# Cross-attention and FFN on eight cores: five weight chunks and four inputs move into the ordered program of the sync engine, under a new order

## The chip, the cores and the metric

The kernel runs on all 8 cores of one Trainium2 chip, with the same program on each core and one eighth of the batch. The metric is the device time of the slowest core in microseconds (us), the median over several runs. The profile is that of one further execution, on its slowest core (core 4).

## The reference

```python
x = x + xattn(layernorm(x), ctx, Wq, bq, Wk, bk, Wv, bv, Wo, bo)   # x, ctx: (64, 64, 256)
x = x + ffn(layernorm(x), w_gate, w_up, w_down)
# xattn: q, k, v = W @ . + b over the 64 channels; 8 heads of 8 channels, 256 positions;
#        rope on the first 4 channels of q and k; softmax(q k^T / sqrt(8)) v; Wo, bo
# ffn:   silu(gate) * up, then down; every input and every weight is rounded to a small
#        block format (blocks of 32, shared power of two) before its product
```

Each core has 8 batches, taken as 4 pairs of 2 batches (128 rows of 64 channels by 256 positions).

## The kernel before

**The work of a pair.** Normalise x (statistics on VectorE, scaling on GpSimd), project q and k and their rotated copies (TensorE, `project_qk`, two halves), rotate them (`first_rotation` on VectorE for pair 0, `rope` on GpSimd for the others), cut q and k into three bf16 parts, and lay the parts out as stacks by DMA: for pair 0 straight from the tile `parts_sb` (`load_first_tiles`, half of them issued by the sync engine, half by ScalarE), for the others through a scratch tensor in HBM (`parts_out`, then `load_stack`). Then, for each of 8 heads of a batch, `scores` (two matmuls, L548) and their row maximum `head_max` (VectorE, L865). There are 64 of each in all. When a batch's 8 maxima are there, `cut_max` cuts them into parts, `turn_max` turns them, `load_max` brings them into the stack, and `scores_t` (one matmul, L562, 64 in all) gives the transposed scores minus the maximum. `exp` (ScalarE, L720) and `pv` (L574, 32 steps of 4 matmuls) follow. Then come the division by the sums (`turn_out`, `invert`, `divide`, `turn_back`), `project_out`, the residual and the second norm. The FFN of the pair follows: round x, `gate_up`, silu, round, `turn_iq`, `down`, `finish`.

**The weights of the FFN** come as six chunks of 512 KB (two each of gate, up, down). Each is rounded in steps on three engines: `w_amax` (VectorE, L1045), `w_power` and `w_inverse` (VectorE, L1050, L1055), `w_scaled` (GpSimd, L1194), `w_anchor` (ScalarE, L804; then a clamp on VectorE, L1063), `w_add` (VectorE, L399), `w_subtract` (GpSimd, L1203), a second clamp (VectorE, L1066, `w_round` with an odd index), `w_quant` (GpSimd, L1208). Then `turn_weights` transposes them on TensorE.

**What sets the order.** Every engine runs a loop `for step in range(STEPS)`, and the table `AT` gives for each stage the steps at which its instances are issued. The table is a list of numbers, written out. Each engine runs its instructions strictly in this order; between engines there are only the waits on semaphores in the functions. `scores` number n waits until n-1 maxima are done, as there are two banks for scores. The bank M2 is passed between many small users with `take`, which waits until the user before has read it out.

**The sync engine's program** first issues, in fixed order and ahead of its loop: x of pair 0, the q and k weights, ctx 0, the tables, weight chunk 0, the v and output weights, x 1, ctx 1, weight chunks 1 to 3, x 2, ctx 2, x 3, ctx 3, a row of ones, and chunks 4 and 5. The loop then issues the stacks, the maxima and the stores.

Of the kernel before, what the change touches and what calls it, by code (L numbers as in the profile page):

```python
# [68 lines left out]
CHUNKS = 6  # L69
# [21 lines left out]
    "project_qk": (3, 4, 13, 15, 31, 34, 53, 58),
    "project_v": (18, 20, 127, 173),
    "turn_max": (49, 64, 85, 114, 138, 163, 196, 220),
    "turn_out": (117, 170, 228, 261),
    "turn_back": (133, 183, 237, 267),
    "project_out": (146, 193, 240, 270),
    "turn_xq": (199, 233, 269, 288),
    "gate_up": (201, 202, 215, 221, 239, 245, 247, 251, 271, 273, 276, 277, 289, 290, 294, 295),
    "turn_iq": (246, 254, 272, 275, 297, 298, 309, 310),
    "down": (262, 278, 304, 311),  # L100
    "turn_weights": (97, 120, 177, 188, 250, 257),
# [1207 lines left out]
```

## Time and profile before

| | us |
|---|---|
| median of 3 runs | 139.5 (138.93 to 139.85) |
| the profiled execution, its own time | 140.0 |
| its span, first to last instruction of core 4 | 137.3 |
| spans of the 8 cores in it | 135.9 to 137.3 |

The profile's span is shorter than the execution's time by 2.7 us, which lie around the instructions. Busy times on core 4: TensorE 100.6 us (73% of the span), VectorE 114.4 (83%), ScalarE 81.9 (60%), GpSimd 81.7 (59%). In tables of stretches PEclk is the granted TensorE clock: 1.00 is 2.4 GHz, 0.50 is 1.2 GHz. In the timeline a bracket gives the idle time of the engine just before the row and what ended it; "x2" means that two instructions are merged into one row.

### The profile page before, as it was taken

What the parts mean: (1) busy time and instruction counts of PE and PEld (TensorE: products, weight loads), DVE (VectorE), ACT (ScalarE), POOL (GpSimd) and SP (SyncE); (2) the same over time, 40 slices, a digit from 0 to 9 for tenths busy, and PEclk for the clock granted to TensorE, in tenths of its full rate; (3) what the DMA queues carried; (4) which work ended last, traced back from release to release, by engine and by line L of the source; (5) the groups of instructions that cost most, each with busy time, mean ns of one, the idle gap of its engine ahead of it and who ended that gap; (6) DMA issues with size and microseconds to landing.
All of it is one profiled execution on the core that took longest, in us unless ns stands there. A gap on an engine that the chain in (4) does not pass through costs nothing.

```text
span 137.3 us, 2261 instructions; the slowest of 8 cores (135.9 to 137.3 us)
## 1 busy us (share of the span) xinstructions
PE 100.6 (73%) x700; PEld 51.2 (37%) x704; DVE 114.4 (83%) x265; ACT 81.9 (60%) x154; POOL 81.7 (59%) x73
## 2 busy tenths in 40 slices
PE   0081780954797789899999999798999848457652
PEld 0070660621162233346543565332443523213330
DVE  5609987399899999999999999998889487999911
ACT  4022640843249978888998998769799624124130
POOL 7504168898969948967919791482478357074000
PEclk9999555599559999999999999999999999985555
DMA  4899965327435833039131200000000010010011
GB/s 113 149 296 331 322 221 96 65 30 148 110 77 163 172 75 106 0 94 230 41 108 33 85 5 0 4 5 2 4 2 0 5 38 0 0 38 0 0 41 38
DMA packets 12931, 11.15 MB, mean 81 GB/s; under 512 B 1387, under 2 KB 11243, under 8 KB 12919
## 3 DMA queue, kind: packets, MB, share of 16 engines
q1 hardware_dynamic: 12023, 10.62, 29.1%
q10 hardware_dynamic: 896, 0.39, 1.7%
q8 instruction: 5, 0.08, 0.3%
q14 instruction: 7, 0.06, 0.1%
HBM read 7.21 MB, written 2.88 MB: 74 GB/s over the span
## 4 chain that ended last, share of the span: by engine, by line
PE 40%; DVE 29%; DMA 10%; ACT 8%; issue 7%; SPq 3%; POOL 1%; DVEq 0%; POOLq 0%
DVE nm L865 11%; PE ps L574 10%; PE ps L562 8%; PE ps L548 8%; DMA x_in<-in_x 6%; DMA k_stack<-parts_sb 4%; PE ps L619 3%; ACT probs L720 3%; PE ps L650 2%; PE ps L633 2%; DVE w_raw L399 2%; DVE w_am L1045 2%; PE ps L668 1%; ACT iq_t L756 1%; PE ps L590 1%
## 5 line engine op out<-in xcount | busy, mean ns | idle before, releaser
L865 DVE TENSOR_REDUCE nm<-ps 128x2 f32<-128x512 f32 x64 | 41.5, 682 | 4.4 <-PE ps L548 4.0
L720 ACT ACTIVATE probs<-ps 128x512 f32<-128x512 f32 x64 | 36.2, 602 | 5.3 <-PE ps L562 3.7
L548 PE MATMUL ps<-k_stack,q_stack 96*128 96x256 bf16 x128 | 25.0, 293 | 9.5 <-DVE nm L865 5.2
L562 PE MATMUL ps<-q_stack,k_stack 99*128 99x512 bf16 x64 | 22.5, 387 | 0.8 <-ACT probs L720 0.5
L574 PE MATMUL ps<-probs,v_sb 128*32 128x256 f32 x256 | 19.2, 389 | 0.0
L548 PEld LDWEIGHTS ps<-k_stack,q_stack 96*128 96x128 bf16 x128 | 10.1, 101 | 23.2 <-DVE nm L865 9.6
L1203 POOL TENSOR_TENSOR w_r<-w_raw,w_anchor 128x1024 bf16<-128x1024 f32 x6 | 12.8, 2130 | 10.0 <-DVE w_raw L399 10.0
L590 PE MATMUL ps<-xn,w_attn_sb 128*128 128x256 f32 x16 | 8.1, 601 | 11.0 <-POOL xn L1149 11.0
L1194 POOL TENSOR_TENSOR w_raw<-w_raw,w_inv 128x1024 f32<-128x1024 f32 x6 | 12.6, 2096 | 2.1 <-DVE w_inv L1055 2.0
L405 POOL TENSOR_TENSOR y<-inter,inv 128x512 f32<-128x512 f32 x6 | 6.5, 1082 | 12.0 <-DVE inv L997 12.0
L1208 POOL TENSOR_TENSOR w_q<-w_r,w_pow 128x1024 bf16<-128x1024 bf16 x6 | 11.6, 1928 | 1.4 <-DVE w_r L1066 1.4
L1045 DVE TENSOR_REDUCE w_am<-w_raw 128x32 f32<-128x1024 f32 x6 | 7.1, 1210 | 4.1 <-DMA w_raw<-in_w_gate 4.1
L783 ACT CAST parts_sb<-qk 128x768 bf16<-128x768 f32 (+1 forms) x8 | 5.8, 775 | 7.3 <-issue 4.6
L562 PEld LDWEIGHTS ps<-q_stack,k_stack 99*128 99x128 bf16 x64 | 5.8, 98 | 10.5 <-ACT probs L720 5.0
L766 ACT ACTIVATE qk_raw<-ps,tables_sb 128x256 f32<-128x256 f32 x8 | 3.4, 471 | 10.0 <-PE ps L590 10.0
L590 PEld LDWEIGHTS ps<-xn,w_attn_sb 128*128 128x128 f32 x16 | 4.4, 312 | 12.3 <-issue 7.5
L756 ACT COPY iq_t<-ps 128x512 bf16<-128x512 bf16 x8 | 4.7, 588 | 6.7 <-PE ps L659 6.7
L574 PEld LDWEIGHTS ps<-probs,v_sb 128*32 128x32 f32 x256 | 5.6, 108 | 7.9 <-issue 5.7
L411 POOL TENSOR_TENSOR iq<-r,pow 128x512 bf16<-128x512 fp8e4 x6 | 6.5, 1082 | 2.4 <-DVE r L1004 2.4
L399 DVE TENSOR_TENSOR w_raw<-w_raw,w_anchor 128x1024 f32<-128x1024 f32 x6 | 7.2, 1208 | 0.0
L590 PE MATMUL ps<-c_in,w_attn_sb 128*128 128x256 f32 x16 | 7.2, 545 | 0.0
L797 ACT ACTIVATE tanh_sb<-ps 128x512 f32<-128x512 f32 x8 | 4.8, 605 | 3.8 <-PE ps L650 3.8
(96 smaller groups left out, 201.5 us busy)
## 6 DMA issues: line engine op xcount, KB each, us to landing
parts_scratch<-parts_sb SPq DMA_DIRECT2D x12, 192.0 KB, 3.6
q_stack<-parts_scratch SPq DMA_DIRECT2D x12, 96.0 KB
k_stack<-parts_scratch SPq DMA_DIRECT2D x6, 192.0 KB
w_raw<-in_w_gate SPq DMA_DIRECT2D x2, 512.0 KB, 7.4
w_raw<-in_w_up SPq DMA_DIRECT2D x2, 512.0 KB, 9.0
w_raw<-in_w_down SPq DMA_DIRECT2D x2, 512.0 KB, 9.4
x_in<-in_x SPq DMA_DIRECT2D x4, 128.0 KB, 8.4
c_in<-in_ctx SPq DMA_DIRECT2D x4, 128.0 KB, 8.2
```

Of the source, the lines that this page charges most:

```text
L399: ops.tensor_tensor(y, y, w_anchor[:, c % 2, :], ALU.add).then_inc(done, 1)
L405: ops.tensor_tensor(blocks(y2[:, n, :]), blocks(inter[:, n, :]), spread(inv2[:, n, :], 16), ALU.mult).then_inc(done, 1)
L548: mm = nc.tensor.matmul(ps[:, S_BANK + hh, qt * T:(qt + 1) * T], q_stack[0:STACK_ROWS, slot, hh, tile, qt * P:(qt + 1) * P], k_stack[0:STA ...
L562: nc.tensor.matmul(ps[:, T_BANK + kt, :], k_stack[0:SHIFT_ROWS, slot, tile, kt * P:(kt + 1) * P], q_stack[0:SHIFT_ROWS, slot, :, tile, :], ...
L574: mm = nc.tensor.matmul(ps[32 * j:32 * j + 32, O_BANK, g * T:(g + 1) * T], v_sb[:, p % 2, kt, 8 * b + 4 * g + j, :], probs[:, quad % 2, j ...
L590: nc.tensor.matmul(ps[:, M0 + i // 2, (i % 2) * T:(i % 2 + 1) * T], w_qk[:, i, :], src, start=True, stop=True).then_inc(s_qkp, 1)
L720: nc.scalar.activation(probs[:, (n // 4) % 2, (n // 2) % 2, n % 2, :], ps[:, T_BANK + n % 2, :], ACT.Exp, scale=HD ** -0.5).then_inc(s_exp, 1)
L865: nc.vector.tensor_reduce(nm[:, b, NM.index("maximum"), at:at + NQ], ps[:, S_BANK + n % 2, :].rearrange("p (q k) -> p q k", q=NQ), AX.X, A ...
L1045: nc.vector.tensor_reduce(chunk(w_am, c, SCALES), blocks(chunk(w_raw, c)), AX.X, ALU.max, apply_absolute_value=True).then_inc(s_wam, 1)
L1194: nc.gpsimd.tensor_tensor(blocks(chunk(w_raw, c)), blocks(chunk(w_raw, c)), spread(chunk(w_inv, c, SCALES), SCALES), ALU.mult).then_inc(s_ ...
L1203: nc.gpsimd.tensor_tensor(w_r[:, c % 2, :], chunk(w_raw, c), w_anchor[:, c % 2, :], ALU.subtract).then_inc(s_wr, 1)
L1208: nc.gpsimd.tensor_tensor(blocks(chunk(w_q, c)), blocks(w_r[:, c % 2, :]), spread(chunk(w_pow, c, SCALES), SCALES), ALU.mult).then_inc(s_w ...
```

## The change

Weight chunks 1 to 5 and the inputs of pairs 2 and 3 become two stages of the table, `load_weights` and `load_inputs`, and the sync engine issues them inside its loop. The row of ones now comes directly after ctx 1. Every stage of `AT` gets new steps, and the table has 318 steps instead of 312. No instruction is added or removed on any engine. Lines behind the table move by one or two.

```diff
 AT = {
+    "load_weights": (3, 4, 5, 47, 75),
+    "load_inputs": (2, 6, 7, 8),
...
-    "first_rotation": (10, 11, 13, 14, 15, 16, 17),
+    "first_rotation": (6, 13, 14, 15, 18, 21, 22),
...
-STEPS = 312
+STEPS = 318
...
             load_x(1)
             load_ctx(1)
-            for c in range(1, 4):
-                load_weight_chunk(c)
-            for p in range(2, PAIRS):
-                load_x(p)
-                load_ctx(p)
             sp.wait_ge(s_one, 1)
             sp.dma_start(k_stack[STACK_ROWS:SHIFT_ROWS].rearrange("r s a t -> r s (a t)"),
                          ones[0:PARTS, :].rearrange("r (o t) -> r o t", o=1)
                          .to_broadcast([PARTS, SLOTS, TILES * T])).then_inc(s_ones, 16)
-            for c in range(4, CHUNKS):
-                load_weight_chunk(c)
 
             for step in range(STEPS):
+                for c in due(step, "load_weights"):
+                    load_weight_chunk(c + 1)
+                for i in due(step, "load_inputs"):
+                    load_x(i // 2 + 2) if i % 2 == 0 else load_ctx(i // 2 + 2)
                 for p in due(step, "parts_out"):
                     parts_out(p + 1)
```

On the sync engine the order is now: ones, x 2, chunks 1, 2, 3, ctx 2, x 3, ctx 3, then the first tiles of both batches of pair 0, `parts_out` of pair 1, chunk 4, and so on. Chunk 5 stands behind the maxima of the second batch and ahead of the stacks of pair 2.

VectorE, from the end of pair 0's first statistics on. The names qk_cos to qk_rest are the rotation of pair 0, `w_am`, `w_pow` and `w_inv` belong to a weight chunk, `bn` and `mv` to the first norm of the next pair. Before:

```order
L1045 TENSOR_REDUCE w_am<-w_raw 128x32
L851 BN_STATS bn<-x_in 128x6
L1050 TENSOR_SCALAR w_pow<-w_am 128x32
L855 BN_AGGR mv<-bn 128x2
L859 TENSOR_SCALAR minus_mean<-mv 128x1
L860 TENSOR_SCALAR var<-mv 128x1
L1019 TENSOR_TENSOR qk_cos<-qk_raw,tables_sb 128x512
L1022 TENSOR_TENSOR qk_sin<-qk_rot,tables_sb 128x512
L1055 TENSOR_SCALAR w_inv<-w_pow 128x32
L1027 TENSOR_TENSOR qk<-qk_cos,qk_sin 128x512
L1031 CAST parts_sb<-qk 128x2x256
L1034 TENSOR_TENSOR qk_rest<-qk,parts_sb 128x512
```

And now, at the same place:

```order
L1018 TENSOR_TENSOR qk_cos<-qk_raw,tables_sb 128x512
L1044 TENSOR_REDUCE w_am<-w_raw 128x32
L850 BN_STATS bn<-x_in 128x6
L854 BN_AGGR mv<-bn 128x2
L1049 TENSOR_SCALAR w_pow<-w_am 128x32
L858 TENSOR_SCALAR minus_mean<-mv 128x1
L859 TENSOR_SCALAR var<-mv 128x1
L1054 TENSOR_SCALAR w_inv<-w_pow 128x32
L1021 TENSOR_TENSOR qk_sin<-qk_rot,tables_sb 128x512
L1026 TENSOR_TENSOR qk<-qk_cos,qk_sin 128x512
L1030 CAST parts_sb<-qk 128x2x256
L1044 TENSOR_REDUCE w_am<-w_raw 128x32
```

The rotation's first product goes ahead of chunk 0, and chunk 1's `w_am` and the statistics of pair 2 come between the first cast and `qk_rest`. Before, chunks 1 and 2 came behind the whole rotation.

TensorE, from the values of pair 0 (L599; L590 is a projection of q and k, from xn or c_in; L548 is `scores`, two matmuls for one head). Before:

```order
L599 MATMUL ps<-w_attn_sb,c_in 128x128 x4
L548 MATMUL ps<-k_stack,q_stack 128x256 x4
L590 MATMUL ps<-xn,w_attn_sb 128x256
L590 MATMUL ps<-c_in,w_attn_sb 128x256
L548 MATMUL ps<-k_stack,q_stack 128x256 x4
L590 MATMUL ps<-xn,w_attn_sb 128x256
L590 MATMUL ps<-c_in,w_attn_sb 128x256
L548 MATMUL ps<-k_stack,q_stack 128x256 x18
```

Now:

```order
L598 MATMUL ps<-w_attn_sb,c_in 128x128 x2
L589 MATMUL ps<-xn,w_attn_sb 128x256
L589 MATMUL ps<-c_in,w_attn_sb 128x256
L589 MATMUL ps<-xn,w_attn_sb 128x256
L589 MATMUL ps<-c_in,w_attn_sb 128x256
L589 MATMUL ps<-xn,w_attn_sb 128x256
L589 MATMUL ps<-c_in,w_attn_sb 128x256
L589 MATMUL ps<-xn,w_attn_sb 128x256
L589 MATMUL ps<-c_in,w_attn_sb 128x256
L547 MATMUL ps<-k_stack,q_stack 128x256 x8
L598 MATMUL ps<-w_attn_sb,c_in 128x128 x2
```

The two halves of pair 2's projection, which stood between the first scores, are now ahead of all of them, and the values of pair 1 come after the first four.

TensorE, at the FFN of pair 0: `ident,xq` turns the rounded x, `gate_t` and `up_t` are the gate and up products that need it, `probs,v_sb` is `pv`. Before:

```order
L562 MATMUL ps<-q_stack,k_stack 128x512 x2
L639 MATMUL ps<-ident,xq 128x128 x2
L650 MATMUL ps<-gate_t,xq_t 128x512 x2
L650 MATMUL ps<-up_t,xq_t 128x512 x2
L548 MATMUL ps<-k_stack,q_stack 128x256 x2
L562 MATMUL ps<-q_stack,k_stack 128x512 x2
```

Now:

```order
L638 MATMUL ps<-ident,xq 128x128 x2
L573 MATMUL ps<-probs,v_sb 32x256 x8
L649 MATMUL ps<-gate_t,xq_t 128x512 x2
L649 MATMUL ps<-up_t,xq_t 128x512 x2
L561 MATMUL ps<-q_stack,k_stack 128x512 x2
```

Two steps of `pv` now stand between the turning of x and the gate product that waits for its read-out.

## Rows read from the trace of the kernel before

**Rows 1.** Busy time by engine of one stretch; columns: stretch, length, PE, PEld, DVE, ACT, POOL, PEclk, DMA share, GB/s.

```profile
57.00:109.87 52.87, 50.78 (x458) 24.72 (x462) 48.17 (x124) 45.47 (x85) 33.01 (x23) 1.00 0.15 40
```

**Rows 2.** The chain that ended last, from 0 to 28 us: start, length, what.

```profile
3.61 7.62 DMA x_in<-in_x
...
11.24 0.43 DVE bn L851
...
12.14 0.60 DVE qk_cos L1019
...
16.69 0.75 SPq L434
...
18.21 6.05 DMA k_stack<-parts_sb
...
24.30 1.03 PE ps L548 x4
25.34 1.71 PE ps L590 x4
```

**Rows 3.** DMA issues of weight chunks 4 and 5: count, KB each, us from issue to landing.

```profile
w_raw<-in_w_down SPq DMA_DIRECT2D x2, 512.0 KB, 9.4
```

**Rows 4.** Timeline of ScalarE, VectorE and GpSimd, 9 to 28 us: start, length, instruction.

```profile
9.43 0.84 ACT L766 ACTIVATE qk_raw<-ps,tables_sb 128x256 f32<-128x256 f32 x2 [7.22 <-PE ps L590]
...
13.25 1.15 POOL L1149 TENSOR_SCALAR xn<-x_in,minus_mean,rstd 128x256 f32<-128x256 f32 x1
...
16.51 2.34 DVE L1045 TENSOR_REDUCE w_am<-w_raw 128x32 f32<-128x1024 f32 x2
...
24.95 1.29 DVE L865 TENSOR_REDUCE nm<-ps 128x2 f32<-128x512 f32 x2 [1.78 <-PE ps L548]
27.48 0.69 DVE L865 TENSOR_REDUCE nm<-ps 128x2 f32<-128x512 f32 x1 [1.25 <-PE ps L548]
```

**Rows 5.** Timeline, places where VectorE and GpSimd work side by side.

```profile
13.44 0.69 DVE L1027 TENSOR_TENSOR qk<-qk_cos,qk_sin 128x512 f32<-128x512 f32 x1
...
20.47 1.30 POOL L1177 TENSOR_TENSOR qk<-qk_cos,qk_sin 128x512 f32<-128x512 f32 x1
20.56 1.25 DVE L1050 TENSOR_SCALAR w_pow<-w_am 128x32 int32<-128x32 int32 x1
...
23.25 1.91 POOL L1194 TENSOR_TENSOR w_raw<-w_raw,w_inv 128x1024 f32<-128x1024 f32 x1
...
28.09 0.97 DVE L1063 TENSOR_SCALAR w_anchor<-w_anchor 128x1024 bf16<-128x1024 bf16 x1
...
35.54 2.12 POOL L1203 TENSOR_TENSOR w_r<-w_raw,w_anchor 128x1024 bf16<-128x1024 f32 x1
...
39.26 0.85 DVE L1066 TENSOR_SCALAR w_r<-w_r 128x1024 bf16<-128x1024 bf16 x1
...
62.77 0.42 DVE L1063 TENSOR_SCALAR w_anchor<-w_anchor 128x1024 bf16<-128x1024 bf16 x1
```

**Rows 6.** Timeline of TensorE, 75 to 110 us.

```profile
75.74 0.60 PE L548 MATMUL ps<-k_stack,q_stack 96*128 96x256 bf16 x4
...
88.27 0.38 PE L650 MATMUL ps<-gate_t,xq_t 128*128 128x512 bf16 x1 [0.69 <-ACT xq_t L751]
...
106.69 0.38 PE L659 MATMUL ps<-ident,iq 128*128 128x128 bf16 x4 [0.35 <-ACT down_t L811]
...
108.78 1.09 PE L619 MATMUL ps<-ident_f,o_sb 128*128 128x128 f32 x8 [0.15 <-ACT o_sb L726]
```

**Rows 7.** The chain that ended last, two pieces between 70 and 76 us.

```profile
70.82 0.54 PE ps L562 x2
...
72.01 0.57 PE ps L574 x8
```

**Rows 8.** Timeline of VectorE and TensorE in the last 20 us.

```profile
128.47 0.42 DVE L1004 TENSOR_SCALAR r<-y 128x512 fp8e4<-128x512 f32 x1
...
130.10 0.59 PE L659 MATMUL ps<-ident,iq 128*128 128x128 bf16 x4 [0.69 <-DVE out_sb L1011]
```

More of the change, by code:

```diff
@@ L91 @@
[L91 to L101, printed above, removed]
+        75, 78, 84, 89, 103, 105, 108, 113, 127, 133, 138, 143, 150, 156, 166, 167, 181, 185, 190, 195, 206, 207, 216,
@@ new lines @@
+        223, 233, 235, 243, 246, 255, 256, 257, 260,
+    ),
+    "project_qk": (3, 4, 15, 17, 27, 28, 55, 57),
+    "project_v": (7, 35, 131, 172),
+    "turn_max": (47, 68, 95, 119, 149, 163, 201, 218),
+    "turn_out": (120, 177, 227, 262),
+    "turn_back": (139, 187, 236, 273),
+    "project_out": (146, 196, 239, 275),
+    "turn_xq": (205, 232, 274, 291),
+    "gate_up": (208, 209, 214, 220, 238, 241, 249, 259, 276, 278, 281, 282, 293, 294, 298, 299),
+    "turn_iq": (244, 258, 277, 280, 302, 304, 315, 316),
@@ L116 @@
-    "gate": (203, 219, 241, 249, 271, 277, 290, 295),
-    "evacuate_iq": (248, 255, 273, 276, 297, 299, 310, 311),
-    "evacuate_weights": (108, 123, 180, 189, 252, 261),
[3 rows of a table added]
+    ),
+    "evacuate_qk": (4, 6, 22, 25, 34, 44, 64, 66),
+    "first_tiles": (26, 37),
+    "high": (14, 31, 51, 76),
+    "middle": (21, 35, 55, 103),
+    "evacuate_v": (33, 36, 133, 173),
+    "evacuate_max": (48, 72, 96, 120, 150, 164, 203, 223),
+    "evacuate_o": (100, 115, 147, 174, 195, 225, 253, 261),
+    "evacuate_back": (140, 190, 238, 274),
@@ L119 @@
+    "evacuate_xq": (207, 234, 275, 291),
+    "gate": (209, 216, 243, 257, 277, 282, 294, 299),
+    "evacuate_iq": (247, 259, 279, 281, 303, 308, 315, 316),
+    "evacuate_weights": (108, 124, 178, 194, 256, 262),
     "max": (
[3 rows of a table removed]
[3 rows of a table added]
     ),
     "cut_max": (
[L125 to L129 removed]
@@ L143 @@
-    "inter_amax": (219, 226, 249, 256, 280, 289, 295, 299),
-    "inner_scale": (233, 237, 261, 264, 288, 292, 304, 305),
-    "inter_round": (238, 241, 269, 270, 292, 296, 306, 309),
-    "inner_quantise": (242, 250, 270, 271, 294, 297, 307, 310),
-    "finish": (266, 286, 308, 311),
-    "w_add": (40, 80, 121, 142, 171, 196),
-    "w_round": (34, 55, 78, 89, 118, 138, 139, 161, 162, 186, 187, 236),
-    "w_anchor": (32, 75, 88, 127, 153, 172),
-    "normalise_x": (3, 11, 30, 40),
-    "rest": (32, 53, 96),
@@ new lines @@
+    "residual": (147, 200, 240, 276),
+    "ln2_stats": (154, 206, 242, 277),
+    "ln2_moments": (156, 212, 250, 278),
+    "ln2_scales": (169, 215, 252, 279),
+    "x_amax": (182, 221, 260, 282),
+    "x_scaled": (190, 227, 265, 286),
+    "x_round": (199, 228, 268, 288),
+    "x_quantise": (201, 230, 270, 290),
+    "silu": (213, 222, 244, 259, 280, 291, 297, 302),
+    "inner": (214, 225, 247, 261, 281, 293, 298, 303),
+    "inter_amax": (218, 233, 249, 264, 283, 294, 301, 304),
+    "inner_scale": (233, 247, 257, 270, 293, 297, 309, 310),
@@ new lines @@
+    "inter_round": (236, 253, 273, 274, 299, 300, 311, 312),
+    "inner_quantise": (237, 255, 274, 275, 300, 302, 313, 315),
+    "finish": (272, 289, 314, 317),
+    "w_add": (37, 63, 117, 141, 176, 202),
+    "w_round": (24, 55, 57, 90, 110, 139, 140, 164, 165, 191, 198, 237),
+    "w_anchor": (18, 49, 97, 137, 144, 157),
+    "normalise_x": (3, 14, 25, 39),
+    "rest": (33, 55, 99),
+    "low": (37, 59, 108),
+    "normalise_x2": (175, 220, 259, 280),
+    "w_scaled": (15, 31, 42, 102, 126, 151),
@@ new lines @@
+    "w_subtract": (51, 76, 131, 144, 179, 207),
+    "w_quant": (80, 91, 157, 166, 192, 240),
+    "w_amax": (7, 16, 25, 28, 59, 102),
+    "w_power": (10, 20, 27, 54, 113, 122),
+    "w_inverse": (12, 26, 34, 58, 124, 125),
+    "x_power": (186, 224, 262, 284),
+    "x_inverse": (188, 226, 263, 285),
+    "inter_power": (229, 235, 251, 266, 287, 295, 305, 306),
+    "inter_inverse": (231, 246, 254, 269, 292, 296, 307, 308),
+    "first_rotation": (6, 13, 14, 15, 18, 21, 22),
+    "rope": (26, 28, 29, 40, 48, 49, 66, 69, 72),
```

62 lines of the change are left out of this document (15 added, 47 removed), and 24 rows, old and new, of the table AT.

## The prediction

> **What bounds the kernel now.** I read the busy times by stretch first, then the chain that ended last in its first 28 us, then the waits in the timeline. From 57 to 109.87 us TensorE is busy for 50.78 of 52.87 us at the full clock of 2.4 GHz, and VectorE for 48.17 [rows 1]. There TensorE holds the end. The reader is to see how little idle time that stretch has: an order can gain there only by starting the stretch earlier or by leaving less work for it. The stretch ends with the last `turn_out` (108.78 us), and a tail of 27.4 us of short steps of the last two pairs' FFN follows, whose order on TensorE is the same in both kernels.
>
> The start is a different case. The chain runs through the load of x 1 (landed at 11.23, as it stands behind chunk 0), the first statistics, pair 0's rotation on VectorE (12.14 to 16.6), the issue of the first tiles at 16.69, and then 6.05 us until the first k tile is there [rows 2]. That tile stands in the sync engine's DMA queue behind chunks 4 and 5, which themselves took 9.4 us to land [rows 3]. The first scores run at 24.30, the first maximum at 24.95. Then TensorE turns to half of pair 2's projection (1.71 us for four matmuls [rows 2]), and VectorE sits idle for 1.25 us ahead of its third maximum [rows 4].
>
> **The change, part by part.**
>
> *The rotation.* ScalarE has read out q and k at 10.27 [rows 4], so `qk_cos` can start at 10.3 instead of 12.1. The rotation itself takes 4.45 us as now (12.14 to 16.6). But `w_am` of chunk 0 (half of 2.34, so 1.17 [rows 4]) and the first norm's small work (0.9, from 11.24 to 12.14 [rows 2]) now lie inside it, as do `w_am` of chunk 1 (1.17) and one more statistic (0.43): 10.3 + 4.45 + 1.17 + 0.9 + 1.17 + 0.43 = 18.4. There is a further wait. The w_pow at 20.56 took 1.25 us, while GpSimd's instruction ran from 20.47 to 21.77, and it ended with it; the clamp at 28.09 took 0.97 where one beside an idle GpSimd took 0.42 [rows 5]. So some short VectorE instructions wait for GpSimd's running one, and the cast is likely such a one: it will meet GpSimd's xn of pair 1 (1.15 us [rows 4]). Chunk 0's `w_scaled` (1.91 [rows 5]) then follows on GpSimd, and chunk 1's w_pow stands beside it. I take 0.7 us for both, between 0 and 1.91. The rotation ends at 19.1, which is 2.5 us later than now.
>
> *The first tiles.* The sync engine needs 1.5 us to the issue of the first k tile (16.69 to 18.21), so it goes out at 20.6. Chunks 4 and 5 are no longer ahead of it. How long it then takes, no row shows: between nothing and the 6.05 of now. I take 2 to 3 us, as its 6.05 us lay behind 1 MB, and it lands at about 23.
>
> *Pair 2's projection.* It is now ahead of all scores. Its xn needs the statistics of pair 2, which on VectorE come right behind the rotation, and two short GpSimd instructions: ready at about 20.6. Both halves at the present 1.71 are 3.4 us, so the first scores run at 24.05 and the first maximum at 24.7: **0.25 us earlier**. This is the later of the two, so the tile's landing costs nothing up to 24.05, and its 6.05 would cost 2.6.
>
> *The gap behind the second maximum* goes, as TensorE has four scores in a row: **1.25 us**. ScalarE's tile of head pair 2 is late next: ScalarE starts its issues at about the same time as now, so I count nothing.
>
> *VectorE up to the 50th maximum.* The 52nd scores wait for 50 maxima. Between the first and the 50th maximum VectorE has the same instructions in both orders except two: one clamp (0.35 net of overlap) has moved ahead of the first, one small cut (0.13) has come in: **0.22 us less**. Clamp and w_pow waits on GpSimd stay. Now the clamps at 28.09 and 39.26 lose 0.55 and 0.43 [rows 5]. In the new order the second clamp of chunk 0 comes right behind the 16th maximum, at about 24.7 + 11.5 + 0.7 = 36.9; it needs GpSimd's subtraction, which now ends at 37.66 [rows 5]. That is a wait of 0.8, against the 0.98 that goes. Net between -1 and +3; I take 0. Behind this clamp stand all later maxima.
>
> So the 52nd scores, now at 75.74 [rows 6], come 0.25 + 1.25 + 0.22 = 1.72 us earlier.
>
> *TensorE from there to the end of `turn_out`.* The new order leaves more for it: 32 `scores_t` instead of 29 and 18 steps of `pv` instead of 17. At 0.27 (half of 0.54) and 0.57 [rows 7] that is 3 x 0.27 + 0.57 = **1.38 us more**. Two waits lose their place: the 0.69 at the first gate product, as two steps of `pv` (1.14) now stand ahead of it, and the 0.35 ahead of the second `turn_iq` [rows 6], ahead of which three steps of `pv` stand instead of two: **1.04 us less**.
>
> *The tail.* One rounding (0.42 less 0.04 of overlap) goes ahead of the quantising and the last but one `finish`, for which `turn_iq` at 130.10 waits [rows 8]: 0.38 later. The rounding of x of the last pair moves ahead of a silu, which gives something back; I take **0.2 more** in all, between -0.4 and +0.4.
>
> *What I cost at nothing.* Chunk 4 goes out behind pair 1's parts, at about 32.5, and its `w_am` is due at about 39; if it took the 9.4 us of now [rows 3], VectorE would stand for 3 us. Chunk 5 goes ahead of pair 2's stacks, needed at the 33rd scores, with some 5 us in hand. The other moves on ScalarE and GpSimd lie beside TensorE's full stretch; one that TensorE must wait for there costs its whole length.
>
> *The sum:* -1.72 + 1.38 - 1.04 + 0.2 = -1.18. The profiled execution took 140.0 us, 0.5 above the median of the runs, so 138.8 for it and **138.3** for the median.
>
> **A rule weighed against this.** The rows say that w_pow waited for GpSimd [rows 5]; but qk (two inputs in SBUF), beside xn from 13.25 to 14.40, took its usual 0.69, and it was xn that took 1.15 [rows 4, 5]. The Trainium skill ("SBUF — State Buffer", section "SBUF: two separate sides") says that VectorE and GpSimd share one pair of ports as an exclusive lock, and that whoever starts first holds it for the whole instruction, against VectorE instructions in a two-port mode and against those with two SBUF inputs. By that rule qk_rest would also stand behind `w_scaled`, for up to 1.91 us; the qk row speaks against it, the w_pow row for the lock. It is the first rival below.
>
> **The rivals.**
>
> *Rotation held.* `w_scaled` of chunk 0 starts on GpSimd ahead of VectorE's cast, or holds qk_rest. The rotation ends at 18.4 + 1.91 = 20.3 instead of 19.1, and with it the statistics, the projection and the first scores: -1.18 + 1.2 = 0, so **139.5**. For it: GpSimd has been idle there, and the instruction is put just beside the rotation. Against: GpSimd's own start of xn is late too.
>
> *Full clock at the projection.* If TensorE ran its 3.4 us of projection at 2.4 GHz, it would take 1.7, and the tile would bound the first scores at about 23: another 1.05 us, **137.2**; if the rest of TensorE's idle time (2.09 in all, 1.04 counted) went too, 136.2. For it: the stretch from 57 us runs at the full clock. Against: TensorE idles just ahead of it, as it does now ahead of the first scores.
>
> *Slower: VectorE behind chunk 0's subtraction.* GpSimd gets chunk 2's `w_scaled` (1.91) ahead of that subtraction, and what makes the subtraction late stops all maxima behind the clamp. With 1.91 and one lock of 1.15 on top it ends at 40.7, 3.06 later: -1.18 + 3.06 = +1.9, **141.4**. It decides from an end of the subtraction past 40.3 (wait of 3.4): then the time is more than 1% above now. Against: `w_scaled` of chunk 0 has moved out of GpSimd's way into idle time.
>
> **How the numbers follow.** My forecast, with its own range of 137.3 to 139.3, has 0.48; rotation held 0.16; full clock 0.17; slower 0.19. A measurement here tells about 1% (1.4 us) from no change. Of the forecast somewhat over half lies below 138.1 (0.26), the rest within 1% (0.22). Faster by over 1%: 0.26 + 0.17 = 0.43. Within 1%: 0.22 + 0.16 = 0.38. Slower: 0.19. For 8 in 10 the range runs from the full clock's lower end, 136.0, nearly to the slower rival, 141.2.
>
> **What would show it.** In the new profile: `qk_cos` at 10.3 and the rotation's end near 19; the first k tile landing 2 to 3 us after its issue; both halves of pair 2's projection directly ahead of the first scores, at half clock; the first maximum near 24.7 and no gap behind the second; a wait below 1 us at chunk 0's second clamp; the last `turn_out` at about 107.4. It is wrong if the first maximum comes past 26, if VectorE stands for over 2 us between the maxima up to the 50th, or if TensorE's idle time from 57 us on grows.

## The result, and the profile after

The changed kernel takes 143.25 us (142.15 to 144.33 over four runs) where the kernel before takes 139.68: a ratio of 1.0243, with a 95% interval of 1.0196 to 1.029. It is slower, by 3.6 us between the medians. The ratio leaves out the run of 144.33 us, which is over 1.5% above the fastest of this kernel. The profiled execution took 143.57 us with a span of 141.7 (core 5), against 140.0 and 137.3 before.

The start went nearly as forecast. Timeline of the changed kernel, 10 to 26 us (columns: start, length, engine, line, instruction, in brackets the idle time before it and what ended it):

```profile
10.30 0.69 DVE L1018 TENSOR_TENSOR qk_cos<-qk_raw,tables_sb 128x512 f32<-128x512 f32 x1 [4.42 <-ACT qk_raw L765]
...
14.80 2.07 POOL L1193 TENSOR_TENSOR w_raw<-w_raw,w_inv 128x1024 f32<-128x1024 f32 x1
16.49 0.93 DVE L1033 TENSOR_TENSOR qk_rest<-qk,parts_sb 128x512 f32<-128x512 f32 x1
...
17.95 0.69 DVE L1040 TENSOR_TENSOR parts_sb<-qk_rest,parts_sb 128x512 bf16<-128x512 f32 x1
...
20.25 0.64 SPq L438 DMA_DIRECT2D k_stack<-parts_sb  x1
20.29 1.22 PE L589 MATMUL ps<-xn,w_attn_sb 128*128 128x256 f32 x2 [1.62 <-POOL xn L1148]
...
23.87 0.86 PE L547 MATMUL ps<-k_stack,q_stack 96*128 96x256 bf16 x4
...
24.54 1.29 DVE L864 TENSOR_REDUCE nm<-ps 128x2 f32<-128x512 f32 x2 [1.29 <-PE ps L547]
...
25.74 1.01 DVE L1054 TENSOR_SCALAR w_inv<-w_pow 128x32 int32<-128x32 int32 x1
```

The rotation ends at 18.64. The first scores follow the projection without a wait, so the tile was there in time, and the first maximum comes at 24.54 (24.95 before [rows 4]). The third comes at 26.67 (27.48 before [rows 4]). It does not wait for scores, but it stands behind `w_inv`, which takes 1.01 us here beside GpSimd's `qk_rest` (25.56 to 26.72) and 0.17 at 20.14.

Ten microseconds later comes the wait that the forecast did not have. Same timeline, 32 to 46 us:

```profile
32.99 4.86 DVE L864 TENSOR_REDUCE nm<-ps 128x2 f32<-128x512 f32 x7
33.34 0.84 SPq L456 DMA_DIRECT2D w_raw<-in_w_down  x1
34.22 0.82 SPq L485 DMA_DIRECT2D q_stack<-nm_t  x1
...
38.04 1.15 POOL L1183 TENSOR_TENSOR qk_rest<-qk,parts_sb 128x512 f32<-128x512 f32 x1
38.11 1.36 DVE L1065 TENSOR_SCALAR w_r<-w_r 128x1024 bf16<-128x1024 bf16 x1
39.88 1.21 DVE L1044 TENSOR_REDUCE w_am<-w_raw 128x32 f32<-128x1024 f32 x1
40.01 1.03 PE L561 MATMUL ps<-q_stack,k_stack 99*128 99x512 bf16 x2 [2.89 <-DMA q_stack<-nm_t]
40.84 1.06 PE L589 MATMUL ps<-xn,w_attn_sb 128*128 128x256 f32 x2
...
44.99 0.38 PE L547 MATMUL ps<-k_stack,q_stack 96*128 96x256 bf16 x2
45.41 2.10 DVE L864 TENSOR_REDUCE nm<-ps 128x2 f32<-128x512 f32 x3 [2.66 <-PE ps L547]
```

And the same place in the kernel before:

```profile
37.00 0.83 SPq L483 DMA_DIRECT2D q_stack<-nm_t  x1
...
40.11 0.63 PE L562 MATMUL ps<-q_stack,k_stack 99*128 99x512 bf16 x1
...
43.46 3.07 DVE L865 TENSOR_REDUCE nm<-ps 128x2 f32<-128x512 f32 x5
```

`q_stack<-nm_t` is the load of the first batch's maxima, 12 KB, without which no `scores_t` can run. It is now issued 2.8 us earlier (34.22, not 37.00), but TensorE runs on it at about the same time (40.01, before 40.11): it lands 5.74 us after its issue, by the chain of waits, where before TensorE ran on it 3.1 us after its issue, without a wait. Directly ahead of it on the sync engine now stands the issue of chunk 4 (512 KB). TensorE waits 2.89 us, then runs pair 3's projection (eight matmuls, 3.4 us), and only then the 17th scores. The 16th maximum had ended at 37.85, which is 1.49 us ahead of before (39.34). The 17th comes at 45.41, 1.95 us behind. All eight cores show the wait, between 1.6 and 3.4 us; on them TensorE runs on the load 4.0 to 5.8 us after its issue.

Busy time by stretch of the changed kernel (columns: stretch, length, PE, PEld, DVE, ACT, POOL, PEclk, DMA share, GB/s): 36 to 45 us, from the 52nd scores to the end of the last `turn_out`, and the tail.

```profile
36.00:45.00 9.00, 6.05 (x17) 3.42 (x16) 6.64 (x13) 3.76 (x7) 4.59 (x3) 0.51 0.46 144
...
77.42:113.33 35.91, 34.02 (x302) 16.39 (x303) 30.11 (x82) 28.94 (x56) 19.55 (x17) 1.00 0.05 14
113.33:141.70 28.37, 16.55 (x81) 7.78 (x79) 19.01 (x52) 6.92 (x13) 8.72 (x9) 0.68 0.06 19
```

The same three stretches of the kernel before:

```profile
36.00:45.00 9.00, 7.66 (x30) 3.90 (x29) 8.56 (x18) 6.29 (x13) 7.37 (x5) 0.73 0.33 95
...
75.74:109.87 34.13, 32.13 (x289) 15.84 (x291) 30.29 (x82) 29.04 (x55) 19.50 (x17) 1.00 0.04 11
109.87:137.30 27.43, 15.01 (x80) 7.48 (x80) 19.62 (x51) 7.05 (x13) 8.66 (x9) 0.74 0.06 19
```

From 36 to 45 us TensorE's busy time times its granted clock is about 6.05 x 0.51 = 3.1 us of work at full clock, by these two means; before it was 7.66 x 0.73 = 5.6. That is the stall seen twice: less time worked, and worked nearer the 1.2 GHz level. The three steps of the forecast add up to the growth of the span, 4.4 us (the execution itself took 3.57 us longer):

| step | before | after | measured | forecast |
|---|---|---|---|---|
| 52nd scores begin | 75.74 | 77.42 | +1.68 | -1.72 |
| from there to the end of `turn_out` | 34.13 | 35.91 | +1.78 | +0.34 |
| tail to the end of the span | 27.43 | 28.37 | +0.94 | +0.2 |
| sum | 137.3 | 141.7 | +4.40 | -1.18 |

The table compares the slowest core of either execution, and core 5 lost the most of all. Over the eight cores the 52nd scores begin at 75.71 on the mean (74.66 to 77.42) and before at 74.90 (74.33 to 75.74), a loss of 0.81. The second step is the same everywhere: 35.90 to 35.91 us on every core, before 34.13 to 34.16. The tail takes 27.8 to 28.4 us, before 27.4 to 28.0, on the mean 0.5 more.

The second step needs a correction of the trace. Core 4 of the kernel before has records of only 13 of the 16 gate and up matmuls of this stretch. Core 1 of the same execution has all, over the same length:

```profile
75.00:109.13 34.13, 32.58 (x292) 15.85 (x291) 30.26 (x82) 29.04 (x55) 19.50 (x17) 1.00 0.04 11
```

```profile
87.31 0.60 PE L650 MATMUL ps<-gate_t,xq_t 128*128 128x512 bf16 x2 [0.47 <-ACT xq_t L751]
```

So TensorE's work grew by 34.02 - 32.58 = 1.44 us (forecast 1.38), and its idle time by 1.89 - 1.55 = 0.34 (forecast -1.04). The wait at the first gate product had been 0.47, not 0.69 [rows 6]. New waits have taken its place: 0.25 for VectorE's `x` at 90.48, and the first of these two rows of TensorE of the changed kernel. The second shows that the wait at `turn_iq` is still there:

```profile
94.62 0.59 PE L649 MATMUL ps<-gate_t,xq_t 128*128 128x512 bf16 x2 [0.63 <-DVE hg L973]
...
110.12 0.38 PE L658 MATMUL ps<-ident,iq 128*128 128x128 bf16 x4 [0.36 <-ACT down_t L810]
```

### The profile page after: what moved, and what is told of

It is laid out like the page before. It is cut to its first block, busy times and chain, and to the rows that moved or that the text cites. A ratio compares the mean times of both kernels' runs of the same rounds, so it can differ in the third digit from the quotient of the medians.

```text
span 141.7 us, 2265 instructions; the slowest of 8 cores (138.4 to 141.7 us)
## 1 busy us (share of the span) xinstructions
PE 106.0 (75%) x704; PEld 51.5 (36%) x704; DVE 113.5 (80%) x265; ACT 81.2 (57%) x154; POOL 79.9 (56%) x73
## 4 chain that ended last, share of the span: by engine, by line
PE 34%; DVE 16%; issue 9%; ACT 9%; POOL 8%; DMA 4%; SPq 3%; POOLq 0%; ACTq 0%; DVEq 0%
DVE nm L864 7%; PE ps L561 7%; PE ps L573 7%; PE ps L547 5%; DMA q_stack<-nm_t 4%; PE ps L667 3%; PE ps L589 2%; ACT probs L719 2%; PE ps L618 2%; SPq L463 2%; PE ps L658 2%; ACT iq_t L755 2%; POOL parts_sb L1188 2%; POOL y L407 1%; DVE w_raw L401 1%
## 5 line engine op out<-in xcount | busy, mean ns | idle before, releaser
L547 PE MATMUL ps<-k_stack,q_stack 96*128 96x256 bf16 x128 | 26.3, 299 | 5.3 <-DVE nm L864 4.3
L561 PE MATMUL ps<-q_stack,k_stack 99*128 99x512 bf16 x64 | 23.1, 397 | 4.4 <-DMA q_stack<-nm_t 2.9
L573 PE MATMUL ps<-probs,v_sb 128*32 128x256 f32 x256 | 19.7, 390 | 0.0
L589 PE MATMUL ps<-xn,w_attn_sb 128*128 128x256 f32 x16 | 8.9, 662 | 12.4 <-POOL xn L1148 12.4
L1193 POOL TENSOR_TENSOR w_raw<-w_raw,w_inv 128x1024 f32<-128x1024 f32 x6 | 11.6, 1937 | 4.2 <-DVE w_inv L1054 4.2
L589 PEld LDWEIGHTS ps<-xn,w_attn_sb 128*128 128x128 f32 x16 | 4.9, 327 | 14.4 <-issue 7.5
L589 PE MATMUL ps<-c_in,w_attn_sb 128*128 128x256 f32 x16 | 8.4, 629 | 0.0
L973 DVE SCALAR_TENSOR_TENSOR hg<-tanh_sb,ps 128x512 f32<-128x512 f32 x8 | 5.5, 684 | 3.2 <-ACT tanh_sb L796 3.1
L1143 POOL TENSOR_TENSOR rstd<-var,minus_half 128x1 f32<-128x1 f32 x4 | 2.8, 695 | 9.1 <-DVE var L859 9.1
```

The source lines that it names most:

```text
L547: mm = nc.tensor.matmul(ps[:, S_BANK + hh, qt * T:(qt + 1) * T], q_stack[0:STACK_ROWS, slot, hh, tile, qt * P:(qt + 1) * P], k_stack[0:STA ...
L561: nc.tensor.matmul(ps[:, T_BANK + kt, :], k_stack[0:SHIFT_ROWS, slot, tile, kt * P:(kt + 1) * P], q_stack[0:SHIFT_ROWS, slot, :, tile, :], ...
L573: mm = nc.tensor.matmul(ps[32 * j:32 * j + 32, O_BANK, g * T:(g + 1) * T], v_sb[:, p % 2, kt, 8 * b + 4 * g + j, :], probs[:, quad % 2, j ...
L589: nc.tensor.matmul(ps[:, M0 + i // 2, (i % 2) * T:(i % 2 + 1) * T], w_qk[:, i, :], src, start=True, stop=True).then_inc(s_qkp, 1)
L1193: nc.gpsimd.tensor_tensor(blocks(chunk(w_raw, c)), blocks(chunk(w_raw, c)), spread(chunk(w_inv, c, SCALES), SCALES), ALU.mult).then_inc(s_ ...
```

## The experiments

In each table below, `load_weights` gives the steps at which chunks 1 to 5 are issued. Times are medians, ratios are to the kernel before.

### Chunk 4 and the load of the first maxima

Chunk 4 behind the first tiles, far ahead of that load:

```diff
-    "load_weights": (3, 4, 5, 47, 75),
+    "load_weights": (3, 4, 5, 31, 75),
```

> Chunk 4's load moves from behind pair 1's parts to directly behind the first tiles of pair 0; nothing else changes. Theory A (the loss is the load of the first maxima, which stands 5.74 us in the sync engine's queue behind chunk 4): this load lands within 3 us, TensorE's idle 2.89 us ahead of scores_t(0) shrinks below 0.5 us, pair 3's projection runs at the full clock (1.7 us less), together up to 4.6 us: 139 to 140.5 us, about the time before. Theory B (the loss is VectorE's chain behind the 16th maximum, with its clamp beside GpSimd, and the second half's order): TensorE's idle time only changes its name, 142 to 143.5 us.

Measured: 140.43 us, ratio 1.0021 (0.9987 to 1.0054). By the ratios, 2.2 of the 2.4% come back from one step number. The load is issued at 33.26, and TensorE does not wait for it on any core. Timeline of this run:

```profile
33.26 0.83 SPq L485 DMA_DIRECT2D q_stack<-nm_t  x1
...
36.06 1.06 PE L561 MATMUL ps<-q_stack,k_stack 99*128 99x512 bf16 x2
```

Chunk 4 earlier still, directly behind ctx 3: `(3, 4, 5, 9, 75)`.

> The changed kernel with chunk 4 behind the last input and ahead of the first tiles of pair 0. Theory A: the first k tile lands about 2 us later, at 22.5 to 23.5 us, still hidden behind pair 2's projection (first scores at 23.9), and nothing stands behind a chunk later, neither the first maxima nor ScalarE's tiles (0.80 us in the run with chunk 4 behind the first tiles): 139.5 to 140.5 us. Rival: the tile comes past 24 and each 1 us of it costs 1 us: 141 to 142 us.

Measured: 140.23 us, ratio 1.004 (1.0003 to 1.0077). The two places of chunk 4, both well ahead of that load, are not told apart.

Is it the place in the sync engine's queue, or the chunk's traffic? In the next kernel ScalarE issues the load of the first maxima on its own queue, directly behind its read-out; chunk 4 stays:

```diff
-                    load_max_rows(i // 2, i % 2)
+                    if i > 0:
+                        load_max_rows(i // 2, i % 2)
...
+                if 2 * p + b == 0:
+                    act.wait_ge(s_nme, 1)
+                    act.dma_start(q_stack[STACK_ROWS:SHIFT_ROWS, 0].rearrange("r h a (q t) -> r (h a q) t", t=P),
+                                  nm_t[:, 0, :]).then_inc(s_mxl[0], 16)
```

> The changed kernel, but the load of the first batch's maxima is issued by ScalarE, directly behind the read-out, so that it doesn't stand behind chunk 4 in the sync engine's queue; chunk 4 stays where the change put it and moves at the same time. Theory A1 (the wait is the place in the queue): it lands within 2.5 us of its issue, at 37 to 37.5 us, TensorE's wait at scores_t(0) is below 0.5 us, and the time is that of chunk 4's move, 140 to 141 us. Theory A2 (the wait is the traffic of chunk 4 itself, whichever queue): it lands as late as now, 39 to 40 us, and the time stays at 142.5 to 144 us.

Measured: 142.66 us, ratio 1.0204 (1.0139 to 1.0269). Next to nothing is gained. Timeline of core 4, one of six cores on which the load took 4.7 to 6.2 us:

```profile
33.30 0.94 SPq L456 DMA_DIRECT2D w_raw<-in_w_down  x1
34.10 0.83 ACTq L741 DMA_DIRECT2D q_stack<-nm_t  x1
...
39.43 1.03 PE L562 MATMUL ps<-q_stack,k_stack 99*128 99x512 bf16 x2 [2.27 <-DMA q_stack<-nm_t]
```

And of core 3, one of two on which it was there within 2.85 us:

```profile
32.49 1.45 SPq L456 DMA_DIRECT2D w_raw<-in_w_down  x1
32.73 0.84 ACTq L741 DMA_DIRECT2D q_stack<-nm_t  x1
...
35.58 1.06 PE L562 MATMUL ps<-q_stack,k_stack 99*128 99x512 bf16 x2
```

The queue is not the cause: on another one the load is late too. What separates the two kinds of core is the time between the issues. On core 3 the load is issued 0.24 us behind the beginning of the chunk's issue, on core 4 0.8 us. On core 3, and on core 5 in the same way, the load's issue also ends first (33.57, the chunk's at 33.94); on the six others it ends last. These two cores have spans of 137.3 us, the six with the wait 138.6 to 140.9. The Trainium skill ("DMA: Bandwidth & Descriptors", section "Issuing engines are not separate DMA queues") says that DMAs of all issuing engines run on the same 16 DMA engines, and that a second issuing engine saves only the issuing time. This run agrees: 5.3 us on ScalarE's queue on core 4 (34.10 to 39.43) and up to 6.2 on the others with the wait, against 4.0 to 5.8 on the sync engine's.

So only the order in time is left. The two neighbouring issues swapped:

```diff
-    "load_weights": (3, 4, 5, 47, 75),
+    "load_weights": (3, 4, 5, 50, 75),
```

> The changed kernel, but chunk 4 is issued directly behind the load of the first maxima instead of directly ahead of it. Theory A2 (a load waits for the traffic of a chunk that is already under way, in whichever queue): the load lands about 2.8 us after its issue, TensorE's wait at scores_t(0) goes, VectorE's w_am of chunk 4 finds its chunk at about 39.5 us and waits less than 0.5 us: 140 to 141 us. Rival (once chunk 4 starts it also holds up a load issued just ahead of it, or the stacks of pair 1 behind it come too late for the 17th scores): 142 us or more.

Measured: 140.41 us, ratio 1.0042 (1.0015 to 1.0069). Timeline of this run:

```profile
34.09 0.83 SPq L485 DMA_DIRECT2D q_stack<-nm_t  x1
34.96 0.43 SPq L456 DMA_DIRECT2D w_raw<-in_w_down  x1
...
36.95 1.06 PE L561 MATMUL ps<-q_stack,k_stack 99*128 99x512 bf16 x2
...
39.95 1.21 DVE L1044 TENSOR_REDUCE w_am<-w_raw 128x32 f32<-128x1024 f32 x1
```

Two adjacent issues swapped are worth 143.25 - 140.41 = 2.8 us, or 2.0% by the ratios. Chunk 4's own maximum still does not wait. Busy times of this run from the 52nd scores to the end of the last `turn_out`:

```profile
73.88:109.78 35.90, 34.01 (x302) 16.41 (x303) 30.12 (x82) 28.95 (x56) 19.59 (x17) 1.00 0.05 14
```

Here the 52nd scores begin at 73.88, 1.86 us earlier than before: the forecast's first step (-1.72), but for chunk 4's place. On the mean of the eight cores they begin at 73.35, 1.55 us earlier than before. From there on the run is like the changed kernel (35.90 against 35.91), and the gain is given back.

The other way round, chunk 4 stays and pair 3's projection goes ahead of the first two `scores_t`, to fill the wait:

```diff
     "scores_t": (
-        53, 54, 61, 63, 65, 69, 71, 73, 82, 83,
+        56, 58, 61, 63, 65, 69, 71, 73, 82, 83,
```

> The changed kernel, but on TensorE the two halves of pair 3's projection stand ahead of scores_t(0) and scores_t(1), as in the kernel before; chunk 4 stays ahead of the load of the first maxima. Theory A (TensorE stands at scores_t(0) for that load with ready work behind it): one half of the projection, 1.7 us at half clock, covers part of the 2.89 us, the idle time shrinks to about 1.2 us, and the time falls by 1.5 to 3 us, to 140.5 to 141.8 us. Theory B (VectorE's chain behind the 16th maximum bounds): the 17th scores don't come earlier in effect, 143 us.

Measured: 143.66 us, ratio 1.0256 (1.0172 to 1.034): missed. The wait did shrink, to at most 0.31 us on cores 4 to 7 and to between 0.28 and 1.26 on cores 0 to 3, but the time did not follow. In one timed execution of 143.94 us the cores with a mean clock of 0.85 to 0.90 had spans of 137.2 to 138.7, those at 0.82 to 0.83 spans of 141.4 to 142.0. The longest spans go with the lowest clock, then; what sets it on some of the cores stays open. Both edits together:

> Chunk 4 directly behind the first tiles of pair 0 and the projection of pair 3 ahead of scores_t(0). Theory A: the wait is gone already with chunk 4's move, so there is nothing left to cover: within 0.5 us of the run with chunk 4's move alone (140.4 us). Theory B: what is left there is VectorE's chain, also the same time.

Measured: 141.52 us, ratio 1.0136 (1.0099 to 1.0173), 1.1 us over chunk 4 early alone: missed. The first `scores_t` then come at 37.4 to 38.6 us on the eight cores, not at 35.7 to 37.2, and the exponentials with them. That this delay is the whole cause was not shown.

### A chunk behind the load, and its maximum

Chunk 4 behind the stacks of pair 1: `(3, 4, 5, 56, 75)`.

> Chunk 4's load moves behind the stacks of pair 1 instead, its w_am then waits for it. Theory A: the load of the first maxima lands early as in the run before this one, but chunk 4 lands only at about 45 us or later, and VectorE's w_am of it stands ahead of the second batch's cuts: 139.5 to 141.5 us. Theory B: 142 to 144 us.

Measured: 148.33 us, ratio 1.0593 (1.0525 to 1.0661), above both expectations. VectorE reaches the chunk's maximum before the chunk is there, and every later maximum of the softmax stands behind it. VectorE of this run:

```profile
46.41 1.22 DVE L1044 TENSOR_REDUCE w_am<-w_raw 128x32 f32<-128x1024 f32 x1 [6.43 <-DMA w_raw<-in_w_down]
```

The same with that maximum moved back too:

```diff
-    "w_amax": (7, 16, 25, 28, 59, 102),
+    "w_amax": (7, 16, 25, 28, 102, 109),
```

> The changed kernel with chunk 4 behind the stacks of pair 1, as in the run of 148.33 us, but VectorE's w_am of chunks 4 and 5 also move back, by about 20 us and by less. Theory D (that run was slow because VectorE stood at chunk 4's w_am with all maxima behind it): the 8 us vanish, no transfer stands in the way of the first maxima, VectorE's block behind the 16th maximum is 1.2 us shorter: 139 to 140.5 us. Rival (the late chunk delays the stacks or the parts of pair 2): 142 us or more.

Measured: 142.37 us, ratio 1.0202 (1.0166 to 1.0237). VectorE's wait is gone, but TensorE now waits 1.03 us for the second batch's maxima, and VectorE is idle for 2.34. Their load is read out at 43.85 and issued only at 45.71, behind the issues of pair 2's parts, which take 3.92 us here and 3.06 in the run of 140.43 us. It then takes 3.1 us, little more than an undisturbed one. So here it is the issue that is late; whether chunk 4 (issued at 39.58) makes those issues longer was not tried.

Chunk 4 early, with its maximum and chunk 0's last addition later:

```diff
-    "w_add": (37, 63, 117, 141, 176, 202),
+    "w_add": (37, 69, 117, 141, 176, 202),
...
-    "w_amax": (7, 16, 25, 28, 59, 102),
+    "w_amax": (7, 16, 25, 28, 67, 102),
```

> Chunk 4 directly behind the first tiles, and on VectorE chunk 4's w_am and chunk 1's w_add (1.21 and 1.22 us) move from ahead of the 17th maximum to behind the 18th and the 19th. If VectorE's block behind the 16th maximum is what holds TensorE there (1.40 and 0.69 us of waits), the 17th maximum comes 2.4 us earlier and the time falls by 1 to 1.5 us against chunk 4's move alone: 139 to 139.5 us. Rival: the same work only moves, VectorE pays it a little later, 140 to 140.6 us.

Measured: 145.05 us, ratio 1.0383 (1.0336 to 1.0431): missed. The addition fell beside GpSimd's `qk` and took 2.31 us instead of 1.22, and a maximum came late. Timeline of this run, then its busy times from 45 to 57 us:

```profile
44.71 1.26 POOL L1176 TENSOR_TENSOR qk<-qk_cos,qk_sin 128x512 f32<-128x512 f32 x1
44.75 2.31 DVE L401 TENSOR_TENSOR w_raw<-w_raw,w_anchor 128x1024 f32<-128x1024 f32 x1
...
47.71 0.61 PE L547 MATMUL ps<-k_stack,q_stack 96*128 96x256 bf16 x2 [2.21 <-DVE nm L864]
```

```profile
45.00:57.00 12.00, 9.43 (x51) 3.01 (x53) 8.57 (x15) 4.51 (x8) 5.08 (x4) 0.57 0.42 116
```

TensorE stood still for 2.21 us. Behind that its clock is at the lower level until about 57 us (0.57 on the mean of the stretch, where the changed kernel has 1.00).

### The loads without the new order, the order without the loads

The new table with the loads issued as before:

> The new order on all engines, with the sync engine's loads issued ahead of the loop in the old fixed order. Theory A: the first maxima's load has no chunk ahead of it and lands soon, no idle at scores_t(0); the first k tile is behind chunks 4 and 5 again and lands at about 24.5 to 26, so that the first maximum comes up to 1.5 us later: 139 to 141 us. Theory B: the order itself is the loss, 142 us or more.

Measured: 142.61 us, ratio 1.0186 (1.0104 to 1.0267). TensorE does not wait for the first maxima's load here. But the order needs the new place of x 2, which lands late behind chunks 1 to 3, and the first maximum comes only at 26.82. VectorE of this run:

```profile
18.69 0.43 DVE L851 BATCH_NORM_STATS2 bn<-x_in 128x6 f32<-128x256 f32 x1 [2.46 <-DMA x_in<-in_x]
```

The table of before with the loads in the loop, `load_weights` at `(3, 4, 5, 28, 55)` and `load_inputs` at `(2, 6, 7, 8)`:

> The old order on all engines with the new issue of loads: chunks 1 to 3 and the inputs early in the loop, chunk 4 directly behind the first tiles of pair 0, chunk 5 behind the stacks of pair 1. Theory A: the first k tile lands 2 to 3 us after its issue at 18.2 us instead of 6.05, the first scores come 2 to 3.5 us earlier than in the kernel before, and VectorE loses the 1.78 us ahead of its first maximum: 137 to 138.5 us. Theory B says nothing of the first scores' cause; if the chunks don't hold the tile, 139 to 140 us.

Measured: 148.07 us, ratio 1.0571 (1.0501 to 1.0641), far above both expectations. The first tile lands early, but chunk 5's maximum stands where it stood before and now waits 6.79 us for its chunk. So chunk 5 forward, right behind chunk 4: `(3, 4, 5, 28, 29)`.

> The old order on all engines with the new issue of loads, chunk 4 and chunk 5 both directly behind the first tiles of pair 0 (the run before with the old order had chunk 5 behind the stacks of pair 1, where VectorE waited 6.79 us for it). Theory A: without that wait, the first k tile's early landing (2.3 us after its issue) keeps the lead of 0.9 us that the 16th maximum had in that run: 138.5 to 139.5 us. Rival: the lead is lost again at VectorE's chain before the 32nd maximum, 140 to 141 us.

Measured: 139.77 us, ratio 0.9991 (0.9958 to 1.0024). Now ScalarE's first tile of the second batch lands late behind 1 MB, on the other queue again; six of the eight cores wait for it. Timeline of this run:

```profile
24.77 1.05 SPq L456 DMA_DIRECT2D w_raw<-in_w_down  x2
26.57 0.62 ACTq L438 DMA_DIRECT2D k_stack<-parts_sb  x1
...
33.40 1.03 PE L547 MATMUL ps<-k_stack,q_stack 96*128 96x256 bf16 x4 [3.27 <-DMA k_stack<-parts_sb]
```

Chunk 5 and its maximum late: `(3, 4, 5, 28, 76)`, last step of `w_amax` 59 to 92.

> The old order with the new issue of loads; chunk 4 directly behind the first tiles, chunk 5 only behind the maxima of the second batch, and on VectorE chunk 5's w_am moves from ahead of the 17th maximum to between the 30th and the 31st. In the run with both chunks behind the first tiles, TensorE waited 3.27 us at the tenth to eleventh scores for a k tile of ScalarE's queue, issued 1.8 us behind the two chunks. Theory A (a chunk delays whatever small load is issued behind it): with one chunk that wait falls below 1 us, VectorE's block behind the 16th maximum is 1.2 us shorter, and the time falls to 136.5 to 138.3 us, faster than the kernel before. Rival: VectorE's and TensorE's later waits take it back, 139 to 140 us.

Measured: 139.35 us, ratio 0.9967 (0.9936 to 0.9998). The wait for that tile is gone on every core, but the time falls by less than forecast. The same with chunk 4 early, `(3, 4, 5, 9, 76)`:

> The old order with the new issue of loads, chunk 4 behind the last input and ahead of the first tiles, chunk 5 behind the maxima of the second batch with its w_am later. Theory A: the first k tile lands up to 2 us later than in the run before this one, VectorE is busy until 21.4 us anyway, so that 1 us of it shows at the first maximum; ScalarE's tiles find an empty queue: 136.5 to 138.5 us. Rival: 139 us or more.

Measured: 139.31 us, ratio 0.9966 (0.9931 to 1.0001). With chunk 4 in the same place the new order takes 140.23: it costs 0.7% against the old one. And with chunk 4 late too, its maximum with it (`(3, 4, 5, 55, 76)`, `w_amax` 58 to 85):

> The old order with the new issue of loads, chunk 4 behind the stacks of pair 1 and chunk 5 behind the maxima of the second batch, and VectorE's w_am of both (2.33 us) moved from ahead of the 17th maximum to behind the 28th and the 30th. If VectorE's block is what holds TensorE between the 16th and the 17th maximum, and TensorE keeps the lead behind it: 137 to 138.5 us. Rival (VectorE pays the 2.33 us back before TensorE's full stretch, or TensorE's clock falls in the new gaps): 139 to 141 us.

Measured: 140.57 us, ratio 1.0076 (1.004 to 1.0112). Between 45 and 57 us TensorE is idle for 3.05 us, where the run of 139.31 us has 1.90.

### What else might be had

In the new order with chunk 4 first, the addition of chunk 5 (`w_add`, 202 to 214) moved behind `hg`, for which TensorE waits at 94.62:

> As the run with chunk 4 ahead of the first tiles (140.23 us, ratio 1.004), but on VectorE the last w_add (1.22 us) moves from ahead of pair 0's first silu to behind it. Theory C (the new order's second half costs, as TensorE waits 0.64 us for hg behind VectorE's w_add): that wait goes, 0.6 us, ratio 0.999 to 1.001. Rival (another wait takes its place): ratio 1.004 as before.

Measured: 144.73 us, ratio 1.035 (1.0318 to 1.0381): missed. Timeline of this run:

```profile
89.92 0.69 DVE L973 SCALAR_TENSOR_TENSOR hg<-tanh_sb,ps 128x512 f32<-128x512 f32 x1 [1.08 <-ACT tanh_sb L796]
90.76 0.59 PE L649 MATMUL ps<-gate_t,xq_t 128*128 128x512 bf16 x2 [0.64 <-DVE hg L973]
...
97.83 1.94 PE L618 MATMUL ps<-ident_f,o_sb 128*128 128x128 f32 x8 [1.96 <-DVE inter L980]
```

The wait is as long as ever: `hg` waits for ScalarE's tanh, not for the addition. But GpSimd's subtraction needs the addition and holds up the next `xn`, for which VectorE is idle for 2.46 us. TensorE then stands for 1.96 us, and the `turn_out` behind it takes 1.94 us for work that takes 1.09 at full clock [rows 6].

Pair 2's projection behind the first four scores instead of between them, in the two best versions (`project_qk` 31, 34 to 33, 37):

> As the run of the old order with chunk 4 ahead of the first tiles (139.31 us, ratio 0.9966), but on TensorE the first half of pair 2's projection stands behind four scores instead of two, the second half behind three more. If TensorE's wait for that projection's input (1.9 us) is what holds VectorE's third maximum (2.54 us idle), VectorE gains 1 to 2 us up to the eighth maximum and the time falls to 137.5 to 138.6 us (ratio 0.985 to 0.992). Rival (VectorE's w_add and its waits for GpSimd give the gain back, or pair 2's later rotation makes VectorE's or GpSimd's order late): 139 to 140 us.

> The same move of pair 2's projection in the old order with chunk 4 directly behind the first tiles (139.35 us, ratio 0.9967). Expected as in the run before this one, ratio 0.985 to 0.992; rival 0.995 to 1.002.

Measured: 140.52 us, ratio 1.0035 (1.0003 to 1.0066), and 140.54 us, ratio 1.0042 (1.0013 to 1.007): missed. The gap behind the second maximum goes, but a clamp then falls beside GpSimd and takes 2.15 us (0.42 alone [rows 5]). Timeline of the first of the two:

```profile
24.54 1.91 POOL L1193 TENSOR_TENSOR w_raw<-w_raw,w_inv 128x1024 f32<-128x1024 f32 x1
24.59 2.15 DVE L1062 TENSOR_SCALAR w_anchor<-w_anchor 128x1024 bf16<-128x1024 bf16 x1 [1.05 <-ACT w_anchor L803]
```

No version found is faster than the kernel before by more than 0.4%.

## Why the prediction was wrong

**The step that failed is "What I cost at nothing".** It asked of chunk 4 whether the chunk would be in time for its own maximum. That it was (39.88, without a wait). It did not ask what is issued behind the chunk. The load of the first maxima is 12 KB and comes next; in the kernel before, the last chunk was issued more than 20 us ahead of it. It lost what it had gained and more: 1.49 us ahead at the 16th maximum became 1.95 behind at the 17th. The swap of the two issues shows that this step costs 2.8 us, and that without it the 52nd scores come 1.86 us early, close to the forecast. One of the prediction's own signs of being wrong came with it: VectorE stood for 2.66 us ahead of the 17th maximum. The chain behind it is in the trace: load, first `scores_t`, projection, 17th scores, since TensorE works through these in order.

**Two waits were counted as gone that were replaced.** The term of -1.04 measured +0.34, and TensorE's idle time from 57 us on grew, which was another of the prediction's signs (2.09 us to 109.87 before, 2.87 to 113.33 now). Part of the -1.04 was never there: 0.22 of the 0.69 were a matmul without a record. The 0.35 at `turn_iq` stayed (0.36), and 0.63 for `hg` and 0.25 for `x` came in. The run with the addition moved shows that the 0.63 hangs on ScalarE's tanh. A trace of before could have shown which instruction would be late next; the forecast looked only at what would stand in front of the old waits. This term makes the difference between a small gain and none: with chunk 4 mended the new order takes 140.2 to 140.4 us, not 138.3. It does not hang on the core or on the wait: the step from the 52nd scores to the end of `turn_out` takes 35.9 us on all cores of the swapped run too, and 34.1 on all cores of the old-order run of 139.31 us.

**The tail** came out at +0.94 instead of +0.2. On the slowest core TensorE is busy 1.54 us longer there at a lower mean clock (0.68 against 0.74). Other runs tell where it comes from: the tail takes 27.8 to 28.4 us on the eight cores of the swapped run as well, where the wait is gone, and 27.4 to 27.5 in the old-order run of 139.31 us. So some 0.5 us of it go with the new order and not with chunk 4's place. How much of that is the one rounding moved and how much the clock was not tried.

**What held.** `qk_cos` at 10.30 and the end of the rotation at 18.64 (forecast 19.1). The first maximum at 24.54 (24.7), bound by the projection and not by the tile. TensorE's added work of 1.44 us (1.38). Chunk 0's second clamp lost 1.36 - 0.42 = 0.94 (forecast 0.8), but not to the instruction named: the subtraction had just ended (38.07), and the clamp ran beside GpSimd's next one, `qk_rest` (38.04 to 39.19). The first tile's 2 to 3 us cannot be read in the changed kernel, where the projection ends later; in the old-order run of 139.77 us the tile took 2.6 us (issued at 17.67, scores at 20.29).

**Right as a sum only.** TensorE's gap behind the second maximum went, but `w_inv` filled most of it, so that the third maximum came 0.81 us earlier, where 0.25 + 1.25 = 1.50 was forecast. That the 52nd scores of the swapped run still come near the -1.72 is therefore in part luck; what made up the difference was not traced.

**The rivals.** Rotation held did not come: `qk_rest` started only 0.38 us before the end of GpSimd's `w_scaled` (16.87) and took 0.24 longer than its usual 0.69. The Trainium skill's rule of the exclusive lock ("SBUF — State Buffer", section "SBUF: two separate sides") has it wait until GpSimd's instruction ends. The trace agrees here, within 0.14 us, as it does for the 2.31 us addition and the two clamps of 1.36 and 2.15. The `qk` row that the prediction set against this rule can be read with it: GpSimd's xn began at 13.25 within VectorE's `qk_sin` (12.65 to 13.33), and it was xn that took longer, 1.15 us instead of 0.56 at 22.73. Full clock at the projection did not come: the eight matmuls from 20.29 to 23.87 took 3.6 us. The slower rival came nearest in time (141.4) and had the mechanism wrong: the clamp lost only 0.94, and the largest loss came from a DMA.

## What to carry to other kernels

When a bulk prefetch is moved, look at every small load issued within the next microseconds, on any queue: price it as late by the bulk transfer's time, and put the load with a consumer waiting first. A wait is gone only when the instruction that would end next there is known to be early; look for it by name in the trace, on a core with all its records. An early gain at the start is worth only what the engines in order behind it keep; follow it to one fixed instruction (here the 17th maximum, then the 52nd scores) before it goes into the sum.
